# Leaving out the state products of each head's first chunk in a gated delta rule layer, with a loop body of eight slots in place of four

## The chip, the cores and the metric

One core of a Trainium2 chip runs the whole program. The metric is the device time in microseconds (us) from start to end of one launch; for the kernel before there are three timed runs and one profiled execution.

## The reference

A layer of linear attention with a gated delta rule, followed by a layer norm, a linear layer and a second layer norm. Batch 2, sequence 1024, model width 256; 16 key heads and 32 value heads of width 128 (each key head serves two value heads). What the change touches is the recurrence over the sequence:

```python
state0 = zeros((batch, heads, DK, DV))
def step(state, inp):
    q_t, k_t, v_t, g_t, b_t = inp
    state = state * exp(g_t)[..., None, None]
    kv_mem = einsum('bhkv,bhk->bhv', state, k_t)
    delta = (v_t - kv_mem) * b_t[..., None]
    state = state + k_t[..., None] * delta[..., None, :]
    out = einsum('bhkv,bhk->bhv', state, q_t)
    return (state, out)
```

Ahead of it come the projections to q, k, v and z, a causal convolution with four taps and silu over q, k and v, and the norm of q and k; behind it a root-mean-square norm of `out` times `norm_w`, a product with silu(z), the output projection, `x + attention`, the layer norm, the linear layer with a scaled weight and a bias, `x + linear`, and the layer norm again. All is float32.

## The kernel before

The recurrence is done in chunks of 128 positions: 8 chunks for each of the 16 key heads, so 128 items, each with U = 4 units (2 batches by 2 value heads). Within a chunk the recurrence is a triangular system. Its matrix `mp[:, r, u, 0]` and the masked query-key product `mp[:, r, u, 1]` are made from k, q and the decays; the inverse of the 16 x 16 blocks on its diagonal is worked out by GpSimd (POOL) with one row at a time, and put together to the inverse of the 128 x 128 matrix by TensorE (PE) in the steps `n`, `sq`, `x`, `w`, `xo`. The state enters in three places: `times_state(5, 0, ...)` is key times state, subtracted from the values on VectorE (DVE) into `dl`; `times_state(7, 1, ...)` is query times state, scaled by ScalarE (ACT) into `os`; and at the end the state is scaled and `kd` times `ys` is added to it (`units(15, ...)` on PE, four operations at L801 on DVE). The name "bank" in a row is one of the eight PSUM banks.

Each engine has a program of its own and waits for the others by semaphores that count up; nothing but the written order and these waits sets when something is done. The program is software-pipelined by hand: in slot t an engine works on item t+3 (projections, convolution, `mp`), on item t+2 (diagonal blocks), t+1 (inverse, first steps) and t (the rest, output). Three slots run ahead of the loop with the later items left out. Then `slots` builds the loop: over the heads, within it over 2 laps, and in the body four slots, r = 0 to 3. A buffer of item t is number t mod 4 of a ring of four, so four slots are a natural body. Here slot 0 to slot 7 mean the slot of a head's chunk 0 to 7 (t mod 8); chunk 0 starts from a zero state, which the kernel before gets by setting two of the scale factors in `sc` of each first chunk to zero, so that the body is the same for every chunk.

PE's order in a slot: query-state product (L344, by the helper `times_state`), projections of k and q for item t+3 (L338), `x` (L389, L390), key-state product (L344), transposes of the output of item t-1 (L489), `w` (L401), two value projections (L338), `xo` (L416), projection z (L424), y (L332, from `dl`), `n` (L357), output product (L332, from `mp`), transposes of k and q (L452), update product (L332, from `kd`), `out_project` of item t-1 (L497), key-key and key-query products (L468), `sq` (L357), transposes of v (L482).

The SyncE (SP) queue carries the diagonal blocks to GpSimd and back through DRAM: when DVE has ended the four `mp` of a slot (L829), it issues `m_rows` (L249), `from_lanes` with the blocks solved meanwhile (L256), `lanes` (L261), eight writes of `tu` (L269), and eight writes that zero the blocks in `mp` (L276). PE waits before y for all eight `tu` (`blocks_out`), for the zeroing of the slot before, for `dl`, `uf` and `og`, and before `out_project` for DVE's sum into `os` (`d_o`, L797), since `out_project` writes the same bank that this sum reads. Weights `wh` (once a head, on the ACT queue) and `wo` are loaded in the loop.

## Time and profile before

| what | us |
|---|---|
| median of 3 runs | 2421.88 |
| lowest, highest | 2420.01, 2425.53 |
| profiled execution | 2422.48 |
| its span, first to last instruction | 2420.5 |
| PE matmul busy | 2342.5 (97%) |
| DVE busy | 2071.6 (86%) |
| ACT busy | 1806.6 (75%) |
| POOL busy | 1707.3 (71%) |

The profile is of one execution. Matmuls overlap in PE's pipeline, so that a row of a timeline that merges several of them runs to the end of the last; the distance from the start of one group to the start of the next is what the group costs. An fp32 matmul stands as two records, and a weight load (PEld) as two also. "Idle before" is time in which the engine did nothing, put down to what ended it; "issue" means that nothing in the profile ended it. The mean granted clock of TensorE over the span is 0.994 of full speed.

### The profile page before, as it was taken

The page shows a single profiled execution, that of the slowest core. Times are in us where ns is not written, and L with a number is a line of the kernel's source. Part 1 is how long each engine was busy: PE and PEld are TensorE (multiplying, and loading weights), DVE is VectorE, ACT ScalarE, POOL GpSimd, SP SyncE. Part 2 cuts the span into 40 slices and gives each one's busy share as a digit, 9 for nine tenths or more (in the row PEclk, how much of TensorE's full clock was granted, in tenths as well). Part 3 has the DMA queues.
Part 4 walks back from the last instruction along what each step waited for, and adds up shares of the span by engine and source line. Part 5 has one row for each costly group of instructions (what it writes and reads, how often), then busy time and mean ns, then how long its engine had stood idle before and what let it go on. Part 6 is the DMA issues. An engine that isn't in the chain of part 4 may idle for free.

```text
span 2420.5 us, 79972 instructions
## 1 busy us (share of the span) xinstructions
PE 2342.5 (97%) x23918; PEld 1960.2 (81%) x23918; DVE 2071.6 (86%) x5470; ACT 1806.6 (75%) x6234; POOL 1707.3 (71%) x4565
## 2 busy tenths in 40 slices
PE   4799999999999999999999999999999999999996
PEld 3588888888888888888888888888888888888885
DVE  3788888888888888888888888888888888888888
ACT  1577777777777777777777777777777777777772
POOL 0677777777777777777777777777777777777774
PEclk9999999999999999999999999999999999999998
DMA  3122222212222221221222112221222212121121
GB/s 135 44 40 54 47 50 49 51 41 47 50 50 51 45 56 37 50 51 45 56 43 57 37 45 56 44 56 42 55 41 44 56 41 58 43 54 42 41 58 38
DMA packets 406620, 120.91 MB, mean 50 GB/s; under 512 B 307064, under 2 KB 384712, under 8 KB 406344
## 3 DMA queue, kind: packets, MB, share of 16 engines
q1 hardware_dynamic: 401992, 103.76, 19.5%
q10 hardware_dynamic: 4608, 16.91, 2.2%
q8 instruction: 9, 0.15, 0.0%
q14 instruction: 11, 0.09, 0.0%
HBM read 71.35 MB, written 44.90 MB: 48 GB/s over the span
## 4 chain that ended last, share of the span: by engine, by line
PE 91%; ACT 4%; DVE 2%; issue 1%; DMA 1%; POOL 1%; SPq 0%; POOLq 0%; DVEq 0%; ACTq 0%
PE bank L338 20%; PE bank L332 16%; PE bank L344 10%; PE bank L424 10%; PE bank L497 9%; PE bank L468 5%; PE bank L357 3%; ACT ys L572 3%; PE bank L401 3%; PE bank L416 3%; PE bank L482 3%; PE bank L389 3%; PE bank L452 2%; PE bank L489 2%; PE bank L305 1%
## 5 line engine op out<-in xcount | busy, mean ns | idle before, releaser
L959 POOL TENSOR_TENSOR tl<-tl,prod 32x14 f32<-32x14 f32 (+6 forms) x1820 | 530.1, 291 | 142.6
L955 POOL TENSOR_TENSOR prod<-lanes,tl 32x14 f32<-32x14 f32 (+6 forms) x1820 | 508.2, 279 | 132.5
L338 PE MATMUL bank<-xw,wh 128*128 (+1 forms) x2096 | 524.1, 392 | 8.7 <-DVE mp L829 4.5
L338 PEld LDWEIGHTS bank<-xw,wh 128*128 128x128 f32 x2096 | 388.8, 191 | 77.5 <-DVE mp L829 5.4
L754 DVE SCALAR_TENSOR_TENSOR cv<-bank,wh,cv 128x256 f32<-128x256 f32 x786 | 356.0, 481 | 94.4 <-ACT cv L567 89.6
L754 DVE SCALAR_TENSOR_TENSOR ckq<-bank,wh,ckq 128x256 f32<-128x256 f32 x786 | 344.4, 479 | 32.8 <-ACT ckq L567 17.0
L567 ACT ACTIVATE ckq<-bank,wh 128x256 f32<-128x256 f32 x262 | 124.3, 474 | 248.9 <-PE bank L338 248.9
L942 POOL TENSOR_TENSOR tl<-lanes,cst 32x256 f32<-32x256 f32 x130 | 109.3, 841 | 272.4 <-DMA lanes<-m_rows 272.4
L344 PE MATMUL bank<-state,kq 128*128 128x256 f32 x1024 | 278.1, 394 | 0.9
L424 PE MATMUL bank<-xw,wh 128*128 (+1 forms) x1048 | 260.9, 390 | 0.0
L497 PE MATMUL bank<-wo,og 128*128 128x256 f32 x1032 | 244.2, 379 | 0.9 <-DVE og L836 0.9
L829 DVE SCALAR_TENSOR_TENSOR mp<-bank,bp,dec 128x256 f32<-128x256 f32 x524 | 216.6, 476 | 0.0
L572 ACT ACTIVATE uf<-bank 64x256 f32<-64x256 f32 x512 | 194.0, 379 | 27.1 <-PE bank L390 20.9
L801 DVE SCALAR_TENSOR_TENSOR state<-state,si,bank 128x128 f32<-128x128 f32 x512 | 143.6, 342 | 82.3 <-PE bank L332 82.3
L424 PEld LDWEIGHTS bank<-xw,wh 128*128 128x128 f32 x1048 | 187.0, 188 | 30.7
L927 POOL TENSOR_TENSOR gm<-gr,cst 128x512 f32<-128x512 f32 x131 | 166.5, 1271 | 59.8 <-DMA gr<-g_rows 54.4
L567 ACT ACTIVATE cv<-bank,wh 128x256 f32<-128x256 f32 x262 | 124.2, 474 | 108.2 <-PE bank L338 108.2
L497 PEld LDWEIGHTS bank<-wo,og 128*128 128x128 f32 x1032 | 186.2, 190 | 21.1 <-issue 1.1
L344 PEld LDWEIGHTS bank<-state,kq 128*128 128x128 f32 x1024 | 174.2, 190 | 26.3 <-issue 4.4
L651 ACT ACTIVATE os<-os,rstd 128x128 f32<-128x128 f32 x512 | 163.6, 390 | 38.5 <-POOL rstd L952 38.5
L647 ACT ACTIVATE dec<-gm,si 128x128 f32<-128x128 f32 x524 | 167.0, 399 | 0.0
L332 PE MATMUL bank<-ys,mp 128*128 128x128 f32 x1024 | 148.3, 288 | 8.0
(135 smaller groups left out, 5529.5 us busy)
## 6 DMA issues: line engine op xcount, KB each, us to landing
gr<-g_rows SPq DMA_DIRECT2D x132, 256.0 KB, 3.2
m_rows<-mp SPq DMA_DIRECT2D x130, 256.0 KB
mp<-cst SPq DMA_DIRECT2D x1040, 4.0 KB, 1.8
tu<-from_lanes SPq DMA_DIRECT2D x1032, 8.0 KB, 1.7
wh<-wall ACTq DMA_DIRECT2D x16, 776.0 KB, 4.5
from_lanes<-tl SPq DMA_DIRECT2D x258, 32.0 KB
lanes<-m_rows SPq DMA_DIRECT2D x130, 32.0 KB, 1.9
wo<-wout ACTq DMA_DIRECT2D x16, 256.0 KB, 2.6
```

The source lines that it names most:

```text
L332: last = nc.tensor.matmul(bank(g, U, P)[:, u], left(u), right(u), start=True, stop=True)
L338: last = nc.tensor.matmul(bank(g, NB, WIN), w[:, n, k, :], xw[:, cx, k, :, :], start=k == 0, stop=k == KT - 1)
L344: last = nc.tensor.matmul(bank(g, NB, 2 * P)[:, b], kq[:, r3, b, n, :], state[:, b].rearrange("p v d -> p (v d)"), start=True, stop=True)
L424: last = nc.tensor.matmul(zb[:, v], w[:, 4 + v, k, :], xw[:, cx, k, :, TAPS - 1:WIN], start=k == 0, stop=k == KT - 1)
L497: last = nc.tensor.matmul(bank(22, NB, HID)[:, b], og[:, NV * b + v], wo[:, v, :], start=v == 0, stop=v == NV - 1)
L567: nc.scalar.activation(dst, bank(g, NB, WIN)[:, :, 0:P], ACT.Copy, scale=taps[:, TAPS * n:TAPS * n + 1]).then_inc(a_tap, 1)
L572: nc.scalar.activation(dst, src, ACT.Copy, scale=scale).then_inc(done, 1)
L647: nc.scalar.activation(dec[:, u], gm[:, u], ACT.Exp, bias=si[:, r1, 0, u:u + 1]).then_inc(a_dec, 1)
L754: nc.vector.scalar_tensor_tensor(dst, bank(g, NB, WIN)[:, :, i:i + P], taps[:, TAPS * n + i:TAPS * n + i + 1], dst, ALU.mult, ALU.add).the ...
L829: nc.vector.scalar_tensor_tensor(mp[:, r1, u], bank(20, 4, P)[:, 2 * (u // NV):2 * (u // NV) + 2], bp[:, u:u + 1], bc(dec[:, u], 1, 2), AL ...
L955: nc.gpsimd.tensor_tensor(part, bc(lanes[:, j, j + 1:], 2, j), bc(tl[:, 0, j, 0:j], 1, n), ALU.mult).then_inc(g_step, 1)
L959: nc.gpsimd.tensor_tensor(tl[:, 0, j + 1:, 0:j], tl[:, 0, j + 1:, 0:j], part, ALU.subtract).then_inc(g_step, 1)
```

## The change

The loop over the laps goes, and the body has the eight slots of a head, with its chunk number known when the program is built. In slot 0 (`has_state` false) the query-state and key-state products, the four `dl` and the four scaled copies to `os` are left out; y takes the values `vt` in place of `dl`, with the other sign at ACT's copy `ys`; DVE copies the output product to `os` in place of adding to it, and copies the update product to `state` in one operation in place of four scaled additions. In slot 7 (`has_next` false) the update product and the four state operations are left out, and in slot 4 the `kd` that only these would use. Semaphore counts are adapted (`with_state`, `updates`), the conditions on the lap around the two weight loads go, and the zeroing of the two factors ahead of the loop goes too. The ring of buffers stays at four.

```diff
+NEWHEAD = NC - AHEAD
+        def with_state(kh, c):
+            return kh * (NC - 1) + c
+        def updates(kh, c):
+            return kh * (1 + U * (NC - 2)) + 1 + U * (c - 1)
         def slots(eng, body):
             for t in range(-AHEAD, 0):
-                body(t, t % RING, t + AHEAD, None)
+                body(t, t % NC, t + AHEAD, None)
             with eng.Fori(0, KH) as kh:
-                with eng.Fori(0, NC // RING) as lap:
-                    for r in range(RING):
-                        body(kh * NC + lap * RING + r, r, lap * RING + r + AHEAD, (kh, lap))
+                for c in range(NC):
+                    body(kh * NC + c, c, c + AHEAD, kh)
...
 # PE
+                has_state, has_next = do3 and r > 0, do3 and r < NC - 1
-                if do3:
-                    pe.wait_ge(d_s, U * m3 + 1)
+                if has_state:
+                    pe.wait_ge(d_s, updates(loop, r))
                     times_state(7, 1, p_qs)
...
-                    pe.wait_ge(d_kd, m1)
...
-                    times_state(5, 0, p_ks)
+                    if has_state:
+                        times_state(5, 0, p_ks)
...
-                    pe.wait_ge(d_dl, 4 * (m3 + 1))
+                    if has_state:
+                        pe.wait_ge(d_dl, U * with_state(loop, r))
...
-                    units(11, p_y, lambda u: uf[:, u, 0:P], lambda u: dl[:, u])
+                    units(11, p_y, lambda u: uf[:, u, 0:P], (lambda u: dl[:, u]) if has_state else (lambda u: vt[:, r3, u]))
...
-                if do3:
-                    pe.wait_ge(a_o1, 4 * (m3 + 1))
+                if has_next:
+                    if has_state:
+                        pe.wait_ge(a_o1, U * with_state(loop, r))
                     units(15, p_up, lambda u: kd[:, r3, u], lambda u: ys[:, u])
...
 # ACT
                 if steady and r == 1:
-                    with act.If(loop[1] < 1):
-                        act.wait_ge(p_wo, m3)
-                        act.dma_start(wo[:], wout[loop[0]]).then_inc(in_wo, 16)
+                    act.wait_ge(p_wo, m3)
+                    act.dma_start(wo[:], wout[loop]).then_inc(in_wo, 16)
...
-                if do3:
+                if has_state:
                     act.wait_ge(p_ot, m3 + 1)
-                    act.wait_ge(p_qs, m3 + 1)
+                    act.wait_ge(p_qs, with_state(loop, r))
                     for u in range(U):
                         nc.scalar.activation(os_[:, u], bank(7, U, P)[:, u], ACT.Copy,
                                              scale=si[:, r3, 2, u:u + 1]).then_inc(a_o1, 1)
+                if do3:
                     copy(uf[top, :, HB:P], by_unit(part(6, top, 1, 2)), p_xo, a_xo, m3)
...
-                if steady and r == 0:
-                    with act.If(loop[1] > 0):
-                        act.dma_start(wh[:], wall[loop[0] + 1]).then_inc(in_w, 16)
+                if steady and r == NEWHEAD - 1:
+                    act.dma_start(wh[:], wall[loop + 1]).then_inc(in_w, 16)
...
 # DVE
-                if do3:
-                    dve.wait_ge(p_ks, m3 + 1)
+                if has_state:
+                    dve.wait_ge(p_ks, with_state(loop, r))
                     dve.wait_ge(a_vt, U * (m3 + 1))
                     for u in range(U):
                         nc.vector.scalar_tensor_tensor(dl[:, u], bank(5, U, P)[:, u], si[:, r3, 2, u:u + 1],
                                                        vt[:, r3, u], ALU.mult, ALU.subtract).then_inc(d_dl, 1)
...
+                if has_state:
+                    dve.wait_ge(a_o1, U * with_state(loop, r))
                     nc.vector.tensor_tensor(os_[:], os_[:], bank(14, U, P), ALU.add).then_inc(d_o, 1)
-                    dve.wait_ge(p_up, m3 + 1)
+                elif do3:
+                    nc.vector.tensor_copy(os_[:], bank(14, U, P)).then_inc(d_o, 1)
+                if has_next:
+                    dve.wait_ge(p_up, with_state(loop, r) + 1)
+                if has_next and not has_state:
+                    nc.vector.tensor_copy(state[:].rearrange("p b v d -> p (b v) d"), bank(15, U, P)).then_inc(d_s, 1)
+                elif has_next:
                     for u in range(U):
                         s_u = state[:, u // NV, u % NV]
...
+                if (r + AHEAD) % NC != NC - 1:
...                 # wait for wk and p_qkt, then kd, as before
-                    add_output(m3, loop[1] * RING + r)
+                    add_output(m3, r)
```

The start of the loop body on PE, from the branch into the loop to y: `bank7` and `bank5` from `state` are the query-state and key-state products, `vn` is `x`, `os` the transposes. Before:

```order
L175 ISA
L344 MATMUL bank7<-state,kq 128x256 x2
L158 REGISTER_ALU
L338 ISA
L338 MATMUL bank2<-xw,wh 128x262
...
L390 MATMUL bank6<-vn 64x64
L344 MATMUL bank5<-state,kq 128x256 x2
L489 MATMUL bank0<-cst,os 128x128 x4
...
L332 MATMUL bank3<-dl,uf 128x128 x4
```

and in the changed kernel:

```order
L183 ISA
L347 MATMUL bank2<-xw,wh 128x262 x2
L159 REGISTER_ALU
...
L398 MATMUL bank6<-vn 64x64
L500 MATMUL bank0<-cst,os 128x128 x4
...
L442 ISA
L341 MATMUL bank3<-vt,uf 128x128 x4
```

Both products from `state` are gone, and the projection and the transposes move up to where they stood. The end of slot 7 on PE, behind `n`; `ys,mp` is the output product, `ys,kd` the update product, `wo,og` is `out_project`. In the kernel before, this is in every slot:

```order
L332 MATMUL bank6<-ys,mp 128x128 x4
L452 MATMUL bank1<-cst,kq 128x128 x4
L332 MATMUL bank7<-ys,kd 128x128 x4
L497 MATMUL bank6<-wo,og 128x256 x4
L468 MATMUL bank4<-kq 128x256 x2
```

and in the changed kernel, in the last slot of the body:

```order
L341 MATMUL bank6<-ys,mp 128x128 x4
L462 MATMUL bank1<-cst,kq 128x128 x4
L508 MATMUL bank6<-wo,og 128x256 x4
L479 MATMUL bank4<-kq 128x256 x2
```

`out_project` moves up to the place of the update product, four transposes behind the output product, whose bank 6 it overwrites.

## Rows read from the trace of the kernel before

**Rows 1.** The page: busy time, and the chain of waits by engine.

```profile
PE 2342.5 (97%) x23918; PEld 1960.2 (81%) x23918; DVE 2071.6 (86%) x5470; ACT 1806.6 (75%) x6234; POOL 1707.3 (71%) x4565
...
PE 91%; ACT 4%; DVE 2%; issue 1%; DMA 1%; POOL 1%; SPq 0%; POOLq 0%; DVEq 0%; ACTq 0%
```

**Rows 2.** Timeline of PE over a head boundary: start, us, engine, line, operation, count.

```profile
948.18 1.06 PE L332 MATMUL bank<-ys,kd 128*128 128x128 f32 x8
949.07 1.89 PE L497 MATMUL bank<-wo,og 128*128 128x256 f32 x8
...
953.09 1.13 PE L344 MATMUL bank<-state,kq 128*128 128x256 f32 x4
954.05 1.93 PE L338 MATMUL bank<-xw,wh 128*128 x8
955.91 0.27 PE L389 MATMUL bank<-vn 64*64 64x64 f32 x2
...
956.53 1.13 PE L344 MATMUL bank<-state,kq 128*128 128x256 f32 x4
957.50 0.60 PE L489 MATMUL bank<-cst,os 128*128 128x128 f32 x4
...
963.04 1.05 PE L332 MATMUL bank<-dl,uf 128*128 128x128 f32 x8
...
962.83 1.07 PEld L332 LDWEIGHTS bank<-dl,uf 128*128 128x128 f32 x8
```

**Rows 3.** Timelines of DVE and ACT in the same stretch.

```profile
947.94 0.69 DVE L797 TENSOR_TENSOR os<-os,bank 128x512 f32<-128x512 f32 x1
...
950.85 0.15 DVE L815 SCALAR_TENSOR_TENSOR var<-sso,eq 128x4 f32<-128x4 f32 x1
...
952.36 1.65 DVE L829 SCALAR_TENSOR_TENSOR mp<-bank,bp,dec 128x256 f32<-128x256 f32 x4
...
954.35 0.85 DVE L773 TENSOR_TENSOR vn<-tu,bank 64x256 f32<-64x256 f32 x2
...
950.47 0.20 ACT L641 ACTIVATION_READ_ACCUMULATOR junk<-os 128x1 f32 x1
```

**Rows 4.** SyncE's queue, same stretch, and the landing of `tu`.

```profile
954.04 0.40 SPq L249 DMA_DIRECT2D m_rows<-mp  x1
...
957.45 3.65 SPq L269 DMA_DIRECT2D tu<-from_lanes  x8
...
DMA to landing us min/median/max: 1.5/1.8/1.9
```

**Rows 5.** Waits of PE's weight loads, whole run: total us, times, longest.

```profile
PEld bank L344 <- issue: 4.4, 15, 0.3
```

**Rows 6.** Queues (packets, MB, share): kind instruction in 100-170 us; all in 170-2390.

```profile
q8 instruction: 6, 0.10, 0.6%
q14 instruction: 7, 0.06, 0.3%
...
q1 hardware_dynamic: 379875, 89.42, 19.1%
q10 hardware_dynamic: 4464, 16.65, 2.3%
```

**Rows 7.** Busy time and counts in the eight slots of one head.

```profile
953.09:1094.85 141.76, 141.26 (x1471) 118.66 (x1472) 123.90 (x328) 110.37 (x385) 103.70 (x280) 1.00 0.22 48
```

**Rows 8.** Waits for `tu`, whole run; loads and `tu` issues of slots 1, 3.

```profile
PEld bank L332 <- DMA tu<-from_lanes: 1.2, 3, 0.5
...
127.55 0.97 PEld L332 LDWEIGHTS bank<-dl,uf 128*128 128x128 f32 x8 [0.33 <-DMA tu<-from_lanes]
...
122.17 4.01 SPq L269 DMA_DIRECT2D tu<-from_lanes  x8
...
163.41 0.74 PEld L332 LDWEIGHTS bank<-dl,uf 128*128 128x128 f32 x6 [0.54 <-DMA tu<-from_lanes]
...
157.75 4.17 SPq L269 DMA_DIRECT2D tu<-from_lanes  x8
```

More of the change, by code:

```diff
@@ L358, in quarters @@
                     last.then_inc(done, 1)
-                if do3:
-                    pe.wait_ge(d_s, U * m3 + 1)
+                if has_state:
+                    pe.wait_ge(d_s, updates(loop, r))
                     times_state(7, 1, p_qs)
-                if steady and r == 1:
-                    pe.wait_ge(in_w, loop[0] * 16 + loop[1] * 16 + 16)
+                if steady and r == NEWHEAD:
+                    pe.wait_ge(in_w, loop * 16 + 32)
                 elif not steady and t == -AHEAD:
@@ L461, in body @@
                     if r == 1:
-                        pe.wait_ge(in_wo, loop[0] * 16 + 32)
+                        pe.wait_ge(in_wo, loop * 16 + 32)
                     out_project(m3)
@@ L558, in body @@
                 m1, mb, m2, m3 = t + AHEAD, t + 2, t + 1, t
-                r1, rb, r3 = (r + AHEAD) % RING, (r + 2) % RING, r
+                r1, rb, r3 = (r + AHEAD) % RING, (r + 2) % RING, r % RING
                 do2, do3 = steady or t + 1 >= 0, steady
+                has_state = do3 and r > 0
                 taps = wh[:, WCOLS:WSLOT]
@@ L615, in body @@
                 if do3:
-                    copy(ys[:], bank(11, U, P), p_y, a_y, m3, -1.0)
+                    copy(ys[:], bank(11, U, P), p_y, a_y, m3, -1.0 if has_state else 1.0)
                 act.wait_ge(d_cv0, m1 + 1)
@@ L665, in _ @@
         def _(dve):
-            nc.vector.memset(state[:], 0.0).then_inc(d_s, 1)
             nc.vector.memset(zs[:, RING - 1], 0.0).then_inc(d_acc, 1)
@@ L730, in _ @@
             dve.wait_ge(pre_a, 9)
-            first = sc[:, 0:ITEMS].rearrange("p (k c) n u -> p c k n u", c=NC)[:, 0]
-            for n in (2, 4):
-                step(nc.vector.memset(first[:, :, n, :], 0.0))
             def body(t, r, cx, loop):
@@ L737, in body @@
                 m1, m2, m3 = t + AHEAD, t + 1, t
-                r1, r3 = (r + AHEAD) % RING, r
-                e2 = (r + 1) % 2
-                do2, do3 = steady or t + 1 >= 0, steady
+                r1, r3 = (r + AHEAD) % RING, r % RING
+                do3 = steady
+                has_state, has_next = do3 and r > 0, do3 and r < NC - 1
                 taps = wh[:, WCOLS:WSLOT]
@@ L766, in body @@
                     dve.wait_ge(pre, 1)
-                    dve.wait_ge(pre_d, 19)
+                    dve.wait_ge(pre_d, 17)
                     dve.wait_ge(rows_via, 32)
@@ L783, in body @@
                                                        vt[:, r3, u], ALU.mult, ALU.subtract).then_inc(d_dl, 1)
+                if do3:
                     gate(m3, (r + RING - 1) % RING)
@@ L817, in body @@
                 nc.vector.tensor_tensor(wk[:], bp[:], si[:, r1, 3, :], ALU.mult).then_inc(d_wk, 1)
-                dve.wait_ge(d_wk, m1 + 1)
-                dve.wait_ge(p_qkt, m1 + 1)
-                nc.vector.tensor_tensor(
-                    kd[:, r1].rearrange("p (b v) d -> p b v d", b=NB), bc(bank(17, 4, P)[:, 0:NB], 2, NV),
-                    bc(by_batch(wk[:]), 3, P), ALU.mult).then_inc(d_kd, 1)
+                if (r + AHEAD) % NC != NC - 1:
+                    dve.wait_ge(d_wk, m1 + 1)
+                    dve.wait_ge(p_qkt, m1 + 1)
+                    nc.vector.tensor_tensor(
+                        kd[:, r1].rearrange("p (b v) d -> p b v d", b=NB), bc(bank(17, 4, P)[:, 0:NB], 2, NV),
+                        bc(by_batch(wk[:]), 3, P), ALU.mult).then_inc(d_kd, 1)
                 if do3:
-                    add_output(m3, loop[1] * RING + r)
+                    add_output(m3, r)
                 dve.wait_ge(p_kk, m1 + 1)
@@ L912, in body @@
                 m1, mb, m3 = t + AHEAD, t + 2, t
-                r1, rb, r3 = (r + AHEAD) % RING, (r + 2) % RING, r
+                r1, rb, r3 = (r + AHEAD) % RING, (r + 2) % RING, r % RING
                 if steady or mb >= 0:
```

3 lines of the change are left out of this document (1 added, 2 removed).

## The prediction, made before the changed kernel had run

> **What bounds the kernel now.** I read the page's shares first, then the chain of waits, the PE timeline over a head boundary, the waits, and last the DMA queues. The page says PE 97% busy, and the chain that ended last is PE for 91% of the span [rows 1]. So each slot is a row of matmuls with hardly a gap. What is to be seen next is how close the other limits lie. In the timeline of PE [rows 2], slot 0 of head 6 begins at 953.09 with the query-state product (L344), the key-state product follows at 956.53, and the product y (L332, from `dl`) begins at 963.04. The SyncE queue has its own chain in the same slot: it issues `m_rows` at 954.04, right when DVE's four `mp` end (952.36 + 1.65 = 954.01) [rows 3, 4], then `from_lanes`, `lanes`, and eight writes of `tu`, the last of them 0.43 us before 957.45 + 3.65, at 960.67. A `tu` write lands 1.5 to 1.9 us after its issue, 1.8 in the middle [rows 4]: at about 962.4. y waits for that landing (`blocks_out`) and PE starts it at 963.04, so this second path has only 0.6 us of room here, and in a slot inside a head, which is shorter by the idle time below, only 0.3 to 0.4. That is the number on which everything turns.
>
> **The change part by part.** *The matmuls left out.* Slot 0 loses the query-state product (954.05 - 953.09 = 0.96 us of PE) and the key-state product (957.50 - 956.53 = 0.97); slot 7 loses the update product (949.07 - 948.18 = 0.89) [rows 2]. Together 2.82 us a head, 45.1 us over 16 heads, if nothing else ended a wait.
>
> *Slot 7.* With the update product gone `out_project` is next, but it waits for `d_o`, DVE's sum into `os` (same PSUM bank), which ends at 947.94 + 0.69 = 948.63 [rows 3]. It can start near 948.7 instead of 949.07: 0.37 us, not 0.89. DVE drops its four state updates and the wait before them, but its `var` needs ScalarE's last sum of squares, which ends at 950.47 + 0.20 = 950.67 [rows 3]; `var` ran at 950.85, so DVE gains about 0.1, and `mp` with it ends near 953.9.
>
> *Slot 0.* The SyncE chain starts from the end of `mp` and none of the removed work lies on it: `tu` is landed at 962.4 - 0.1 = 962.3. PE on its own, without the key-state product, would be there sooner: `vn` ends at 954.35 + 0.85 - 0.1 = 955.1, and from there L389, L489, L401, four projections and z are 963.04 - 955.91 - 0.97 = 6.2 us, so 961.3, and an estimated 0.3 for ScalarE's copies out of the bank that the next projection needs. So y starts at 962.3 and gains 963.04 - 962.3 = 0.7 us against the same slot of before. Of it 0.3 is the idle time of the loop boundary: the page of waits has PE's weight load L344 waiting 4.4 us in 15 times for issue [rows 5], which is the end of the inner and outer loop, once a head; one loop in place of two removes the second branch and the setting of a register. The rest, 0.4, is what comes back of 2.82. Sum: 15 x 0.3 + 16 x 0.4 = 10.9 us less.
>
> *DVE and ScalarE work left out* (four `dl`, four scaled copies, a copy in place of four updates, one `kd` in slot 4) is no path of its own: DVE's time in slots 1 to 6 is behind PE, where [rows 1] has it 86% busy against 97%. I count it at nothing; its bounds are 0 and, if every DVE saving moved `mp`, 0.6 us a head more.
>
> *The length of the code.* The body of before is four slots, that of after eight. In 100 to 170 us, when the body is run for the first time, 6 packets of 16 KB (0.10 MB on q8, which I take for PE's) and 7 of 8 KB (0.06 MB on q14) of kind "instruction" are moved; from 170 to 2390 the queue table has no such row [rows 6]. So four slots stay in the engines' buffers. One head holds 1471 + 1472 PE instructions [rows 7], that is, by 6 packets for half of them, 12 packets or nearly 200 KB. No row tells how much the buffers hold. I take it that they don't hold eight slots, since what was loaded in 100 to 170 us is close to what was run, and nothing of the code behind the loop was loaded during it. Then all of it is loaded again each head: some 24 to 26 packets, 400 in the run.
>
> The Trainium skill (Runtime: NRT & Kernel Launch, "Instruction fetch mechanics") gives the buffer as 2048 instructions on PE and 512 on the others, refilled in blocks, and says that a taken branch out of the window forces a fetch before execution goes on. By this PE (about 3000) and POOL can't stay resident. The same section calls the refill of straight code mostly hidden; by that the next term would be zero, 2418 in place of 2436. The trace agrees with the first, as far as it shows four slots resident, and speaks against the second.
>
> *What a refill costs while it runs beside the SyncE chain.* The only slots of before that run during refills are the first four, and only there does y wait for `tu`: 1.2 us in 3 times, of the whole run [rows 8]. With the instruction packets beside them the eight `tu` issues took 4.01 and 4.17 us instead of 3.65 [rows 4, 8], and the weight load of y stood idle for 0.33 and 0.54. A load usually begins 0.2 us before its matmul (962.83 against 963.04 [rows 2]), so the matmuls came 0.13 + 0.34 = 0.5 us late at the least, 0.87 at the most. I take 0.6 for four slots. Over 32 - 1 such stretches: 18.6 us. Bounds: 0, and 1.2 x 31 = 37.
>
> *The branch back.* At the end of a head the first block of the loop must be loaded before anything can issue. No row of before shows such a stall. From below it is nothing, since PE has cover. Without the query-state product, the boundary's 0.3 and slot 7's 0.37, PE could start its projections at 953.09 - 0.67 = 952.4; they take 955.91 - 954.05 = 1.86 us and aren't needed done before `vn` (955.1), so 0.9 us may pass. After that y has 0.7 more, since it waits for `tu` until 962.3 and PE's own way ends at 961.6. PE's sequencer also reads some way ahead of the matmuls, by what no row shows; I put 0.6 on it, and have a cover of 2.2 us. From above: the longest landing of a small DMA (1.9) plus the block itself, (0.6% of 16 x 70 us) / 6 = 1.1 us [rows 6], is 3.0 us; twice that if the next block comes only after it, 6.0. I take 2.6 us, 0.4 over the cover, 16 times: 6.4 us. Bounds 0 and (6.0 - 2.2) x 16 = 61.
>
> **Sum.** The profiled execution took 2422.5 us, 0.6 over the median of the three. 2422.5 - 10.9 + 18.6 + 6.4 = 2436.6; against the median, 2436.
>
> **The rivals.** (1) *All removed PE time comes back.* For it: PE's 97%. Against it: `d_o` and `tu` above. 2421.9 - 45.1 - 4.5 = 2372. Chance 0.03. (2) *The eight slots stay in the buffers, or refills are hidden,* and only the wait for `tu` limits the gain: 2421.9 - 10.9 = 2411. For it: the one-pass loading of before, and that lap one is also the start of the pipeline, which could explain its waits. Against: the `tu` issues were slow exactly where the packets ran. Chance 0.22. (3) *Reloaded, but the stall at the branch stays within the cover and the collisions at half the price:* 2421.9 - 10.9 + 9 = 2420. Chance 0.13; it is the case of no change. (4) *The branch stall is long:* two blocks in turn, near 5 us on PE, decides from a stall over 2.2 us. 2421.9 - 10.9 + 18.6 + 2.8 x 16 = 2474. Nothing in the trace excludes it. Chance 0.09. The forecast, refill plus a short stall, has 0.53 with an own range of 2424 to 2458.
>
> **How the numbers follow.** A measurement of this kernel tells 0.2%, 4.8 us, from no change. Faster than 2417: rivals 1 and 2 and a little of 3, 0.28. Within it: most of 3 and the low edge of the forecast, 0.14. Slower: the rest, 0.58. The range must take in rival 2 (2411) with some room and leaves out rival 1 and most of 4: 2404 to 2468.
>
> **What would show it.** In the profile of after: rows of kind "instruction" of about 200 packets of 16 KB and 200 of 8 KB in the DMA queues (rival 2 wants some 20 in all). PE's weight load L341 (y) waiting for `tu<-from_lanes` in many slots, not 3 times, and in slot 0 of every head. At the head boundary an idle time of PE before the first projection of 1 us or more, "issue". In slot 7 `out_project` waiting for DVE's `os` by about 0.5 us. PE's busy time less by about 45 us and its share near 94%. I am wrong in the main step if the instruction rows stay at some 20 packets; wrong in the price if they are there and y hardly waits for `tu`; wrong in the first part if slot 0 is shorter by more than 1.5 us.

## The result, and the profile after

| | us |
|---|---|
| before, median of 4 runs (lowest, highest) | 2422.7 (2420.01, 2425.53) |
| after, median of 4 runs (lowest, highest) | 2524.53 (2520.61, 2528.67) |
| ratio | 1.0422, 95% interval 1.0410 to 1.0435 |
| span of the profiled execution, before and after | 2420.5 and 2518.6 |
| mean granted clock of TensorE, before and after | 0.994 and 0.979 |

The change makes the kernel 102 us slower. The forecast had the direction, with 2436, but its range ended at 2468.

First the page of after: the busy times and the chain, which answer to [rows 1], and the rows of kind "instruction" of the queue table, which answer to [rows 6].

```profile
PE 2351.3 (93%) x23662; PEld 1937.9 (77%) x23662; DVE 2037.4 (81%) x5275; ACT 1789.7 (71%) x6170; POOL 1689.9 (67%) x4565
...
q8 instruction: 224, 3.67, 0.6%
q14 instruction: 287, 2.35, 0.4%
...
PE 55%; DMA 10%; DVE 9%; SPq 9%; issue 7%; ACT 5%; POOL 4%; POOLq 0%; DVEq 0%; ACTq 0%
```

PE was 91% of the chain and is 55%; DMA, SyncE's queue and DVE have taken the rest, and 7% of the span is "issue", that is, nothing that the profile shows. The code is loaded again and again: 224 packets of 16 KB and 287 of 8 KB, where before had 9 and 11 in the whole run. And PE is busy for 2351.3 us, 9 more than before, although 2.8 us of matmuls a head were taken out. So something else makes the matmuls' own records longer.

The waits, answering to [rows 5] and [rows 8]. Columns: engine, tile and line, what ended the wait, us in total, times, longest. The weight load (PEld) comes ahead of its matmul and so shows the longer idle time; the row of PE is what the array itself lost.

```profile
PEld bank L347 <- issue: 65.7, 27, 4.3
PEld bank L341 <- DMA tu<-from_lanes: 53.2, 65, 1.9
PEld bank L508 <- DVE os L803: 10.8, 16, 0.7
...
PE bank L347 <- issue: 57.9, 16, 4.1
PE bank L341 <- DMA tu<-from_lanes: 27.1, 40, 1.4
PE bank L508 <- DVE os L803: 7.0, 16, 0.4
```

L347 is the first projection after the end of the loop, L341 is y, L508 is `out_project`. PE's idle time is 2518.6 - 2351.3 = 167.3 us against 2420.5 - 2342.5 = 78.0 before, 89.3 more; the three rows of PE sum to 92.0.

The head boundary on PE, which answers to [rows 2]. Columns of a timeline: start, length, engine, line, operation, out<-in, how many are merged, and in brackets the idle time ahead and what ended it.

```profile
1130.31 1.99 PE L508 MATMUL bank<-wo,og 128*128 128x256 f32 x8 [0.44 <-DVE os L803]
...
1133.73 0.65 PE L493 MATMUL bank<-cst,vch 128*128 128x128 f32 x4
1138.18 3.61 PE L347 MATMUL bank<-xw,wh 128*128 128x262 f32 x8 [3.80 <-issue]
...
1143.85 2.01 PE L347 MATMUL bank<-xw,wh 128*128 128x262 f32 x8 [0.16 <-ACT uf L584]
...
1148.23 0.94 PE L341 MATMUL bank<-vt,uf 128*128 128x128 f32 x7
```

The same stretch on SyncE's queue [rows 4]:

```profile
1135.52 0.39 SPq L257 DMA_DIRECT2D m_rows<-mp  x1
...
1140.30 3.69 SPq L277 DMA_DIRECT2D tu<-from_lanes  x8
```

And on DVE [rows 3]:

```profile
1133.84 1.66 DVE L842 SCALAR_TENSOR_TENSOR mp<-bank,bp,dec 128x256 f32<-128x256 f32 x4
1138.88 0.42 DVE L775 TENSOR_TENSOR vn<-tu,bank 128x256 f32<-128x256 f32 x1 [3.39 <-issue]
```

Two things are to be seen. After the last transposes (1133.73 + 0.65 = 1134.38) PE does nothing for 3.80 us, and DVE nothing for 3.39 between `mp` and `vn`, both for "issue": I read it as the code of the next head not being there, which pe8 below bears out. Then eight projection matmuls take 3.61 us where the same eight took 1.93 before [rows 2]. The windows of the same stretch say why (columns: stretch and its length, PE busy, granted clock, DMA share, GB/s):

```profile
1134.90:1138.30 3.40, 0.12 (x1) 1.00 0.34 82
1138.50:1141.80 3.30, 3.30 (x11) 0.50 0.25 40
1141.80:1145.10 3.30, 3.14 (x42) 0.99 0.19 17
```

Right behind the idle time the granted clock is 0.50, the lower of the two levels (1.2 GHz in place of 2.4), and then comes back. At this boundary nobody waits for `tu`: its last write is issued before 1140.30 + 3.69 = 1143.99 and y starts at 1148.23.

The distance from the end of one y to the end of the next, averaged over the heads but the first, is the measure that I use from here on. In before it is 17.72 in each slot and 18.04 over the boundary. The columns are the slot in which the first of the two y stands; "head" is the sum of eight.

| kernel | 0 | 2 | 4 | 6 | 7 (boundary) | head |
|---|---|---|---|---|---|---|
| before | 17.72 | 17.72 | 17.72 | 17.72 | 18.04 | 142.1 |
| after | 18.32 | 18.71 | 18.15 | 18.43 | 21.83 | 148.6 |

Slots 1, 3 and 5 are 17.72 or 17.73 in both. So 6.5 us a head have come, 3.8 at the boundary and 2.7 in slots 0, 2, 4 and 6. The experiments take these two apart.

### The profile page after: what moved, and what is told of

Read it like the earlier page. It is cut to its first block, busy times and chain, and to the rows that moved or that the text cites. A ratio compares the mean times of both kernels' runs of the same rounds, so it can differ in the third digit from the quotient of the medians.

```text
span 2518.6 us, 77762 instructions
## 1 busy us (share of the span) xinstructions
PE 2351.3 (93%) x23662; PEld 1937.9 (77%) x23662; DVE 2037.4 (81%) x5275; ACT 1789.7 (71%) x6170; POOL 1689.9 (67%) x4565
## 4 chain that ended last, share of the span: by engine, by line
PE 55%; DMA 10%; DVE 9%; SPq 9%; issue 7%; ACT 5%; POOL 4%; POOLq 0%; DVEq 0%; ACTq 0%
PE bank L341 13%; PE bank L347 12%; SPq L277 7%; PE bank L433 6%; PE bank L508 5%; PE bank L353 4%; DMA from_lanes<-tl 4%; DMA tu<-from_lanes 4%; DVE mp L842 3%; ACT ys L584 3%; PE bank L479 2%; PE bank L462 2%; PE bank L366 2%; PE bank L397 2%; PE bank L425 2%
## 5 line engine op out<-in xcount | busy, mean ns | idle before, releaser
L972 POOL TENSOR_TENSOR tl<-tl,prod 32x14 f32<-32x14 f32 (+6 forms) x1820 | 521.9, 287 | 142.6
L347 PE MATMUL bank<-xw,wh 128*128 128x262 f32 x2096 | 547.7, 405 | 66.3 <-issue 57.9
L968 POOL TENSOR_TENSOR prod<-lanes,tl 32x14 f32<-32x14 f32 (+6 forms) x1820 | 499.9, 275 | 134.7 <-POOL tl L972 2.6
L347 PEld LDWEIGHTS bank<-xw,wh 128*128 128x128 f32 x2096 | 400.9, 197 | 143.4 <-issue 65.7
L433 PE MATMUL bank<-xw,wh 128*128 128x256 f32 x1048 | 262.5, 392 | 0.0
L508 PE MATMUL bank<-wo,og 128*128 128x256 f32 x1032 | 245.9, 381 | 7.9 <-DVE os L803 7.0
L353 PE MATMUL bank<-state,kq 128*128 128x256 f32 x896 | 242.0, 393 | 0.0
L433 PEld LDWEIGHTS bank<-xw,wh 128*128 128x128 f32 x1048 | 188.4, 189 | 30.9
L508 PEld LDWEIGHTS bank<-wo,og 128*128 128x128 f32 x1032 | 186.3, 191 | 31.7 <-DVE os L803 10.8
L965 POOL TENSOR_TENSOR rstd<-var,mhalf 128x4 f32<-128x4 f32 x128 | 130.1, 1017 | 117.0 <-DVE var L827 116.6
L353 PEld LDWEIGHTS bank<-state,kq 128*128 128x128 f32 x896 | 152.4, 190 | 19.1
L341 PE MATMUL bank<-ys,mp 128*128 128x128 f32 x1024 | 148.3, 288 | 8.0
```

The lines of the kernel that those rows point to most:

```text
L341: last = nc.tensor.matmul(bank(g, U, P)[:, u], left(u), right(u), start=True, stop=True)
L347: last = nc.tensor.matmul(bank(g, NB, WIN), w[:, n, k, :], xw[:, cx, k, :, :], start=k == 0, stop=k == KT - 1)
L353: last = nc.tensor.matmul(bank(g, NB, 2 * P)[:, b], kq[:, r3, b, n, :], state[:, b].rearrange("p v d -> p (v d)"), start=True, stop=True)
L433: last = nc.tensor.matmul(zb[:, v], w[:, 4 + v, k, :], xw[:, cx, k, :, TAPS - 1:WIN], start=k == 0, stop=k == KT - 1)
L508: last = nc.tensor.matmul(bank(22, NB, HID)[:, b], og[:, NV * b + v], wo[:, v, :], start=v == 0, stop=v == NV - 1)
L968: nc.gpsimd.tensor_tensor(part, bc(lanes[:, j, j + 1:], 2, j), bc(tl[:, 0, j, 0:j], 1, n), ALU.mult).then_inc(g_step, 1)
```

## Is it the length of the code, and whose

My theory after the result: a body that doesn't fit in an engine's instruction buffer costs a stall at the loop's end and packets beside the SyncE chain; the arithmetic left out has little to do with the loss. The rival: the new dependences (out_project after `os`, y after `vt`) or the new order cost the time. Seven kernels do the whole work of before and have the body of some engines written out for eight slots. The edit is the same in all, a flag of `slots`, given for PE in `pe8`, for DVE, ACT and POOL in `rest8`, for all five engines in `all8`, and for one engine in `dve8`, `act8`, `pool8` and `sp8` (SyncE):

```diff
-        def slots(eng, body):
+        def slots(eng, body, wide=False):
...
+                if wide:
+                    for c in range(NC):
+                        body(kh * NC + c, c % RING, c + AHEAD, (kh, c // RING))
...
-            slots(pe, body)
+            slots(pe, body, wide=True)
```

In `rest8`, `all8` and `act8` ScalarE's two conditions on the lap become conditions of the program text (`if loop[1] == 0:` in place of `act.If`).

**all8.**

> The kernel before with all its work, but the loop body of every engine written out for the eight slots of a head (one loop in place of two). Theory A (the length of the code costs the time: reload at the branch back, and packets of code beside the tu writes): about 224 + 290 instruction packets, PE idle some 4 us at each of 15 head boundaries, y waiting for tu in some 60 slots; 2525 to 2550 us, that is not faster than the changed kernel. Theory B (the omission itself brings new waits, the eight slots are harmless): within 10 us of 2418, since only the 0.3 us of the second branch go. Theory C (mine before the run: stall of 2.6 us, 0.6 us of collisions per four slots): 2440 to 2450.

**pe8.**

> All the work of before, eight slots written out on PE alone, the other engines keep four. Theory A: about 224 packets of 16 KB and hardly any of 8 KB; PE's branch takes 4 to 4.5 us against 0.2, so 3.8 to 4.2 us a head, and some 1 to 2 us a head from packets beside the tu writes: 2500 to 2520. Rival (the stall of DVE, ScalarE and GpSimd decides, PE's is covered by PE's queue): under 2450.

**rest8.**

> All the work of before, eight slots written out on DVE, ScalarE and GpSimd, four on PE and SyncE. Theory A: some 290 packets of 8 KB, 16 KB ones as before (9); DVE's vn comes 3 to 3.5 us late once a head and PE waits for it; collisions under 1 us a head: 2465 to 2490. Rival (only PE's branch matters): 2420 to 2435.

Measured:

| kernel | median | ratio (95% interval) | 0 | 2 | 4 | 6 | boundary | 16 KB, 8 KB packets |
|---|---|---|---|---|---|---|---|---|
| all8 | 2509.51 | 1.0362 (1.0343 to 1.0381) | 17.90 | 18.07 | 18.06 | 17.97 | 22.79 | 224, 288 |
| pe8 | 2497.37 | 1.0312 (1.0293 to 1.0331) | 17.83 | 17.81 | 17.77 | 17.84 | 22.68 | 225, 11 |
| rest8 | 2444.68 | 1.0094 (1.0076 to 1.0113) | 17.80 | 17.92 | 17.75 | 18.00 | 18.93 | 9, 287 |

The waits of PE's weight load and matmul in pe8 (L351 is the first product of the body, L339 is y):

```profile
PEld bank L351 <- issue: 47.6, 15, 3.5
PEld bank L339 <- DMA tu<-from_lanes: 11.5, 34, 1.1
...
PE bank L351 <- issue: 44.1, 15, 3.3
```

In all8:

```profile
PEld bank L351 <- issue: 50.0, 15, 3.6
PEld bank L339 <- DMA tu<-from_lanes: 24.9, 54, 1.0
```

In rest8, with the first instructions of DVE's and GpSimd's body:

```profile
DVE vn L778 <- issue: 17.9, 15, 1.4
PEld bank L339 <- DMA tu<-from_lanes: 15.8, 46, 0.6
...
POOL nkr L926 <- issue: 28.5, 15, 2.1
```

What follows: with no arithmetic left out and no dependence changed, the longer code alone costs 3.6%, 88 of the 102 us. As the main cause the rival is out. PE's code is the larger part (75 us): at the boundary its weight load is idle for 47.6 / 15 = 3.2 us, in each head. The other three together cost 23 us, less than I had expected; y's wait for `tu` appears there too, 46 times. With all written out (+88) the parts nearly add up (75 + 23 = 98).

Left over is a riddle: all8 computes everything and is 15 us faster than after, where I had expected that it would not be faster. I come back to it with pad20.

**dve8, act8, pool8, sp8** ask which of the three it is, and whether writing out a body costs anything by itself when it fits.

> The kernel before with VectorE's body alone written out for the eight slots of a head (full work, all other engines with four). Theory: DVE's 460 recorded instructions a head, plus its waits, don't stay in its buffer, although they are fewer than ScalarE's 498 and GpSimd's 564. In the kernel with all three written out the 8 KB queue moved 294 packets where before has 18 in that count, 276 more or 17 a head; shared by length DVE's part is 5.2 a head, so about 100 packets here, and the time about 0.2 to 0.4% (5 to 10 us) over before. Rival: DVE's body stays, the packets are GpSimd's and ScalarE's: 18 packets and the time of before within 0.1%.

> The kernel before with ScalarE's body alone written out for eight slots. Theory: it is loaded again each head, about 5.6 packets a head, 18 + 90 = about 108 in the run, and its cost is hidden as long as ScalarE is not waited for: 0 to +0.2% of time. Rival: nothing is loaded again (18 packets, time of before), or ScalarE's refills hold up the copies that PE's projections wait for, +0.5% or more.

> The kernel before with GpSimd's body alone written out for eight slots. Theory: most of what the three bodies cost together (+22 us) comes from here, since GpSimd is the only one of the three whose branch is followed by an idle time of 2.5 us, and its normalisation factors and solved blocks lie ahead of DVE's vn and of the tu writes: about 18 + 100 packets, +0.4 to +0.7% (10 to 16 us), the slot over the head boundary near 18.7 us. Rival: the cost is that of packets of all three beside the tu writes, then GpSimd's share is a third, +0.3% (7 us), and the boundary slot stays within 0.2 of 18.04.

> A control: the kernel before with SyncE's body alone written out for eight slots, 234 recorded instructions a head, less than what DVE and ScalarE have in four slots. Theory (only a body that doesn't fit is loaded again, writing it out costs nothing by itself): 18 packets of 8 KB as before and 0.999 to 1.001 of its time. Rival: any loop written out to eight slots loads again or delays the tu chain at the boundary: about 18 + 40 packets and +0.2% or more.

| kernel | median | ratio (95% interval) | slots that changed | 8 KB packets | recorded instructions of its body, 4 and 8 slots |
|---|---|---|---|---|---|
| dve8 | 2431.47 | 1.0042 (1.0025 to 1.0059) | boundary 18.73 | 103 | 237 and 460 |
| act8 | 2424.20 | 1.0012 (1.0003 to 1.0022) | slot 2, 17.90 | 103 | some 255 and 498 |
| pool8 | 2424.85 | 1.0012 (1.0002 to 1.0022) | slot 6, 17.88; boundary 18.09 | 103 | 285 and 564 |
| sp8 | 2421.07 | 0.9996 (0.9986 to 1.0005) | none | 12 | 120 and 234 |

The queue row of dve8 and of the control sp8:

```profile
q14 instruction: 103, 0.84, 0.1%
```

```profile
q14 instruction: 12, 0.10, 0.0%
```

And the waits of dve8, then of pool8:

```profile
DVE vn L778 <- issue: 15.4, 15, 1.2
PEld bank L396 <- issue: 53.6, 128, 1.1
```

```profile
POOL nkr L926 <- issue: 28.2, 15, 2.1
PEld bank L396 <- issue: 43.7, 128, 0.3
```

The control holds: a body that fits costs nothing. The other three load 92 packets more each, in equal parts, although DVE's body is shorter than GpSimd's by a fifth. But my order was wrong. I had given GpSimd the largest part, since its stall is the longest (28.2 / 15 = 1.9 us), and it costs 3 us; DVE's stall is 1.0 us and costs 10. The two rows of L396, which is PE's product from `vn`, show the reason: in dve8 PE's weight load there has 53.6 - 43.7 = 9.9 us more to wait, in pool8 nothing (its 43.7 is what before has there too). `vn` is the first thing that DVE does in a slot and PE wants it soon; GpSimd's `nkr` has slack. The stall of a loop's end costs what the first instruction of the body is waited for, not its length.

## What the arithmetic left out is worth

**skip4** leaves the same products out on PE but keeps the body of four slots: PE jumps over them by a condition on the lap. DVE, ACT and POOL do all they did before (the factors are zero in the first chunk, so that what stands in the bank doesn't count). Since PE no longer signals the products, ScalarE's wait for them goes and DVE waits for the transposes (`p_ot`) in their place; one matmul ahead of the loop gives the bank a content. noqk and noall below have the same edits.

```diff
+                def unless_first(work):
+                    if r == 0:
+                        with pe.If(loop[1] > 0):
+                            work()
+                    else:
+                        work()
...
-                    times_state(7, 1, p_qs)
+                    unless_first(query_state)
...
-                    times_state(5, 0, p_ks)
+                    unless_first(lambda: times_state(5, 0, None))
...
+                if do3 and r == RING - 1:
+                    with pe.If(loop[1] < 1):
+                        update()
```

> The four-slot body of before; PE alone leaves out the two state products in slot 0 and the update product in slot 7, by a branch on the lap, DVE and ScalarE still do their part (times a factor of zero). So the omission without the longer code. My step (only 0.4 us a head comes back, because out_project waits for DVE's sum and y for the tu writes): 6 us less, from which the cost of four branches a lap is to be taken, 2414 to 2422; PE waits for tu in slot 0 of every head. Rival (all removed PE time comes back): 2375 to 2385.

Measured: 2418.24 (2416.65 to 2419.86, 11 runs), ratio 0.9985, interval 0.9976 to 0.9994. The boundary is 17.47 (before 18.04), slot 3 is 17.85 (between these two y stand the conditions whose work is done, and they cost 0.13), the rest 17.72. PE's timeline over the boundary:

```profile
946.14 1.05 PE L333 MATMUL bank<-dl,uf 128*128 128x128 f32 x8
...
949.82 1.99 PE L512 MATMUL bank<-wo,og 128*128 128x256 f32 x8 [0.34 <-DVE os L811]
...
963.60 1.16 PE L333 MATMUL bank<-dl,uf 128*128 128x128 f32 x8 [0.61 <-DMA tu<-from_lanes]
```

Of 2.82 us of matmuls taken out 0.57 come back, and the rows name what takes the rest: `out_project` waits for `os`, y for `tu`, as the prediction had it. Of 16 x 0.57 = 9 us only 3.5 show in the time: the conditions take 2 us, and in the profiled execution the first y of the run ends 3.5 us later than in before (114.3 against 110.8), which no run here explains.

**flatskip4** is skip4 with PE's two loops made one of 32 laps, to win the loop boundary's 0.3 us as well.

```diff
+            with eng.Fori(0, KH * NC // RING) as n:
+                lap = n % (NC // RING)
+                kh = n // (NC // RING)
+                for r in range(RING):
+                    body(n * RING + r, r, lap * RING + r + AHEAD, (kh, lap))
```

> As skip4, and PE's two nested loops are one loop over the 32 laps, with head and lap worked out from its counter, so that the second branch and its register moves at a head's end go. If the 0.3 us of idle time at each head boundary is the nested loop: 3 to 5 us less than skip4, 2413 to 2416. Rival (the arithmetic on the counter costs as much in every lap): 2418 to 2425.

Measured: 2418.76 (2415.56 to 2420.41, 11 runs), the same ratio 0.9985 and the same interval; boundary 17.41. The 3 to 5 us that I had expected over skip4 aren't there, presumably because y waits for `tu` there anyway.

**noqk** and **noall** ask how far the limit of `tu` reaches, by taking products out of every slot of the four-slot kernel: noqk the query-state and key-state product (their banks keep old contents, so the output lacks the state's part in `dl` and `os`), noall the update product as well.

```diff
-                    times_state(7, 1, p_qs)
...
-                    times_state(5, 0, p_ks)
...
-                    units(15, p_up, lambda u: kd[:, r3, u], lambda u: ys[:, u])
```

> The four-slot kernel before with the query-state and key-state products left out in every slot (DVE and ScalarE still read the banks; the output is therefore not the layer's). Tests the first step apart from code length. My step (y waits for the eight tu writes, which land 8.3 us after mp's end, and 9.0 us pass from there to the next mp): a slot becomes 17.3 in place of 17.72 us, 0.43 less, 2365 to 2370, and PE waits for tu in all 128 slots. Rival (the removed PE time, 1.83 us a slot, comes back): about 2190.

> As noqk, and the update product left out in every slot too (output not the layer's). My step: out_project then waits for DVE's sum into os and DVE's var for ScalarE, so only 0.1 to 0.35 us more a slot come back: 2320 to 2355. Rival: 0.89 us more a slot, 2250 or less.

Measured: noqk 2397.28, ratio 0.9897 (0.9879 to 0.9915), slots 17.54; noall 2375.34, ratio 0.9807 (0.9789 to 0.9825), slots 17.32 to 17.45. From the waits of noqk (PE's busy time is 92% there):

```profile
PE bank L333 <- DMA tu<-from_lanes: 71.2, 128, 2.4
...
PEld bank L339 <- DVE mp L827: 57.3, 98, 2.8
```

With 1.9 us of matmuls gone from each slot, the slot is shorter by 0.18. y waits for `tu` in all 128 slots, and the projections wait for DVE's `mp`. I had expected more than twice the gain (about 0.43 a slot). My reading, which no run isolates: I had counted the room between PE and `tu` once, but the `mp` from which the chain starts hangs on y of the slot before, so that chain and slot shorten together only as far as DVE's and SyncE's part allows. noall, expected at 2355 or less, missed by 20; its own step, the update product, brought 0.17 us more a slot, within the 0.1 to 0.35 that I had given it. The limit is thus even nearer than the 0.3 to 0.4 us that I read from [rows 2, 4].

## Where a packet falls

**pad20** is after with five small matmuls (20 instructions) ahead of PE's loop. They do nothing for the layer; they only shift where in the body the block boundaries of the code lie.

```diff
+            for _ in range(5):
+                nc.tensor.matmul(ps[7][:, 0:16], ones, flat(gall)[:, 0:16], start=True, stop=True)
```

> The changed kernel with five small products more on PE ahead of the loop (20 instructions, under 1 us), which move the places in the loop body at which PE enters a new block of 256 instructions. Theory A (a packet of code that falls among the tu writes, 3 to 7 us after mp's end, delays their landing by 1.1 us, one that falls at 2.4 us by 0.5): with the boundaries at the offsets of all8, tu lands 8.8 us after mp on average in the slots with packets and not 9.4, so about 0.5 us x 4 a head less, 25 to 35 us: 2490 to 2500. Rival (the longer waits come from the omission itself, such as y reading vt or the shorter slot 0): 2524, as the changed kernel.

Measured: 2482.49 (2481.36 to 2485.45, 4 runs), ratio 1.0253, interval 1.0238 to 1.0269: 42 us less than after with the same work, more than I had hoped for. Slots 0, 2, 4, 6: 17.99, 18.09, 17.73, 18.00; boundary 20.99. Head: 146.0, against 148.6 of after and 148.0 of all8.

y's weight load waits for `tu` for 23.5 us in all, where it was 53.2 in after:

```profile
PEld bank L343 <- DMA tu<-from_lanes: 23.5, 51, 2.1
```

The trace has the start of each packet. In the heads but the first, PE loads 208 packets of 16 KB. In all8, pe8 and pad20 69 to 74 of them begin 2 to 3 us after the end of a slot's `mp` and at most 5 between 3 and 9 us. In after only 14 do, and 60 begin between 3 and 8 us after it, which is when the eight `tu` writes are under way. Three slots side by side, all with the chain of SyncE from `m_rows` on. First after, slot 2 of head 7 without a packet (from 1175.39) and slot 3 of that head with one (from 1193.10), each with y's weight load behind it:

```profile
1175.39 0.39 SPq L257 DMA_DIRECT2D m_rows<-mp  x1
...
1178.69 3.63 SPq L277 DMA_DIRECT2D tu<-from_lanes  x8
...
1183.85 1.07 PEld L341 LDWEIGHTS bank<-dl,uf 128*128 128x128 f32 x8
...
1193.10 0.40 SPq L257 DMA_DIRECT2D m_rows<-mp  x1
...
1196.42 5.06 SPq L277 DMA_DIRECT2D tu<-from_lanes  x8
...
1203.21 0.97 PEld L341 LDWEIGHTS bank<-dl,uf 128*128 128x128 f32 x8 [1.67 <-DMA tu<-from_lanes]
```

The queue table of after between 1196.0 and 1198.6 has the packet:

```profile
q8 instruction: 1, 0.02, 3.0%
```

Then pad20, the same slot 3:

```profile
1178.82 0.40 SPq L257 DMA_DIRECT2D m_rows<-mp  x1
...
1182.14 4.42 SPq L277 DMA_DIRECT2D tu<-from_lanes  x8
...
1187.83 0.97 PEld L343 LDWEIGHTS bank<-dl,uf 128*128 128x128 f32 x8 [0.58 <-DMA tu<-from_lanes]
```

Its queue table has the packet between 1180.8 and 1182.4, that is, ahead of nearly all of the `tu` writes:

```profile
q8 instruction: 1, 0.02, 5.3%
```

From `m_rows` to y's load it is 1183.85 - 1175.39 = 8.46 us without a packet, 1187.83 - 1178.82 = 9.01 with one ahead of the `tu` writes, and 1203.21 - 1193.10 = 10.11 with one among them. (Packets of the 8 KB queue run in both of the last. A late y of slot 3 lengthens the distance that stands under 2 in the tables.) All slots say the same. In slots 2, 4 and 6, which have no packet beside the chain, the last `tu` lands 8.3 us after the end of `mp` in before, all8, pad20 and after alike. In slots 1, 3, 5 and 7 it is 8.3 in before, 8.6 in pe8, 8.7 in rest8, 8.8 in all8, 8.9 in pad20 and 9.4 in after.

This answers most of the riddle: after was slower than all8 because leaving out 38 of PE's 3073 recorded instructions a head (matmuls, weight loads and what the queue itself does) had shifted its block boundaries to a bad place, an accident of the change and no property of the arithmetic. The slots account for 1.8 of the 2.6 us a head that pad20 wins. The other 0.8 is at the boundary, where PE's idle time is 3.0 us on average in pad20 and 3.7 in after:

```profile
PE bank L349 <- issue: 46.8, 16, 3.2
```

So the stall too depends on the layout; why it does, no run tells. With the packets at like places (pad20 against all8, 27 us), what is left out is worth 2.0 us a head, 1.8 of it at the boundary. I take it that under a stall PE's own work is what is waited for: y of slot 0 waits for `tu` in neither, but in the first head of pad20.

**The clock, from the boundaries of pad20.** Among its 15 boundaries that I can compare, three have no stretch at half clock, six a short one and six one twice as long, in the same kernel:

| half clock behind the stall | boundaries | y to y, mean (range) |
|---|---|---|
| none | 3 | 19.43 (19.36 to 19.52) |
| short | 6 | 20.75 (20.63 to 20.98) |
| long | 6 | 21.75 (21.43 to 22.07) |

Two of them, in windows (columns as before): the boundary at 2143, without, and that at 1268, with a long one.

```profile
2143.30:2145.00 1.70, 0.03 (x1) 1.00 0.52 152
2145.00:2147.00 2.00, 2.00 (x8) 1.00 0.35 68
...
1268.20:1270.00 1.80, 0.00 (x0) 0.81 0.53 142
1270.00:1272.00 2.00, 1.92 (x5) 0.50 0.24 63
1272.00:1274.00 2.00, 2.00 (x8) 0.50 0.27 21
```

So the half clock costs 1.3 us when short and 2.3 when long. In all8, which also has boundaries of each kind (3, 7 and 5), it is 21.06, 22.76 and 23.89: 1.7 and 2.8. What PE did before is nearly the same in all: busy, then idle for about 3 us for "issue". The idle time was 3.01 us ahead of a boundary without a fall and 2.78 and 3.15 us ahead of one with it, so its length alone doesn't decide; what does, stays open here. In after all 15 boundaries have the fall, ten short and five long, and in pe8 too, with idle times from 2.7 us on; in before, rest8 and skip4, where PE isn't idle that long, none has.

The Trainium skill (TensorE: Matmul & The Clock Gate, Part 1) says that the gate lets pass either all or half of the clock pulses and that an idle array gets the half. The rows at 0.50 and 1.00 show these two levels. They also show the array idle for some 3 us and granted 1.00 all that time, in three boundaries of pad20 without any fall behind it.

## Why the prediction was wrong, point by point

- *What bounds the kernel.* Held. y waits for `tu` 65 times in after, 54 in all8, 128 in noqk. One sign missed: I had looked for that wait in slot 0 of every head, and after has it there in the first head only, since behind the stall `tu` is early; skip4, without the stall, has it in all 16. The room was read rightly in kind and somewhat too wide (noqk).
- *Slot 7:* `out_project` waits for DVE's `os`. Held: 10.8 us in 16 times, 0.68 each in the weight load and 7.0 / 16 = 0.44 in the matmul (I had said about 0.5).
- *Slot 0 and the sum of the gain, -10.9.* The mechanism held. Skip4, which has it without longer code, has 0.57 us a head from slots 7 and 0 together, where I had 0.7; that is 9 us, of which 3.5 show in the time. That the boundary's 0.3 could be won separately was wrong (flatskip4).
- *The code is loaded again, some 200 + 200 packets.* Held: 224 + 287. The Trainium skill (Runtime: NRT & Kernel Launch, "Instruction fetch mechanics") says that a taken branch to code outside the window forces a fetch before execution goes on; the packets and the 3.80 us at the boundary agree. It calls crossing a block in straight code mostly hidden: for PE's blocks alone that nearly agrees (pe8's slots inside a head are longer by 0.05 to 0.12 us), for after it doesn't (0.4 to 1.0 us in every second slot), and the measurement decides.
- *Refills beside the SyncE chain, 0.6 us per four slots (1.2 a head).* The mechanism held, the size was right for a layout in which PE's packets start ahead of the `tu` writes (all8: 17.90 + 18.07 + 18.06 + 17.97 - 4 x 17.72 = 1.1 a head; pad20 0.9), and wrong for that of after: 18.32 + 18.71 + 18.15 + 18.43 - 4 x 17.72 = 2.7 a head. My price came from lap one [rows 8], one sample of the packets' places, and I treated it as the price of a packet. Even my upper bound (37 us) was below 2.7 x 15 = 41.
- *The branch back, stall 2.6 us, cover 2.2, cost 0.4 a head (6.4 us).* **This is the step that failed most.** The boundary cost 21.83 - 18.04 = 3.8 us more. The idle time was 3.7 us on average, not 2.6: the branch's own record on PE lasts 4.4 us in the middle of 16, and 0.2 in before. It is 3.5 in pe8, where no other engine loads at the same time, 3.8 in all8, where all do, and 3.6 in pad20; so most of the difference goes with the layout and little with the other engines' loading. And the cover was not 2.2. What came back of it: the half clock cost after (10 x 1.3 + 5 x 2.3) / 15 = 1.6 us a head by pad20's prices and (10 x 1.7 + 5 x 2.8) / 15 = 2.1 by all8's; I take 1.8. Without it the boundary would be near 21.83 - 1.8 = 20.0, that is 2.6 above skip4's 17.47; and of 3.7 us idle 0.3 are the usual idle time of the boundary [rows 5]. So an estimated 3.4 - 2.6 = 0.8 were covered. That is near what PE has in hand at this place, by skip4's row (0.61 of idle time ahead of y). The terms that I had added to it, 0.9 for work ahead of `vn` and 0.6 for a sequencer that reads ahead, brought next to nothing: `vn` was itself late by 3.39 us, for "issue" too, and the idle time is that of the matmuls, so that any reading ahead is already in it.
- *The half clock.* Missing from the prediction altogether: before has none between 100 and 2380 us. It cost about 1.8 us a head, 27 in all. The mean clock gives an upper figure: (0.994 - 0.979) x 2518.6 = 38 us, part of which fell on idle time. It is also part of why PE's busy time didn't fall by the 45 us that I had named as a sign: skip4, with the same products gone, has 2314.5 us, 28 less than before, and after has 37 more than skip4. The clock isn't all of it, as rest8, without a fall at any boundary, has 2350.6.
- *Rivals.* Rival 4, the long stall (2474, chance 0.09), was nearest, and it was short for the same two reasons, clock and packet places. I had allowed an upper bound of 61 us for the stall and then cut the range at 2468 by its low chance.

The sum again, per head, forecast and measured: gain -0.7 and -0.6; packets beside the chain 1.2 and 2.7; stall over its cover 0.4 and 2.6; half clock 0 and 1.8. Together 0.9 and 6.5, and 6.5 x 15 = 98 us is nearly the difference of the two spans (2518.6 - 2420.5 = 98.1). The split of the boundary between stall and clock uses the price from other kernels, as after has no boundary without the fall; the sum of the two, and 2.7 for the slots, are measured directly.

That the length of the code is the cause is shown (all8, pe8, sp8 against before). That the place of PE's packets is what sets after apart from all8 is shown by pad20 as to its effect, since 20 instructions moved 42 us; it is one layout beside that of after. For the slots the mechanism, packets among the `tu` writes, is borne out by the packets' times and by the landings in all slots; for the 0.8 us at the boundary it stays open. How the transfers get in each other's way (which of 16 DMA engines, which queue) I didn't test.

The better version is the plain one: skip4, a body of four slots with jumps over the products, at 0.9985 of before (0.9976 to 0.9994). It beats after clearly and before by 3.5 us, which is next to nothing.

## What to carry to other kernels

Before writing out a loop body further, look at the rows of kind "instruction" in a steady stretch of the trace. If there are none and the longer body would bring some, price the loop's end first: each engine stalls there, and what that costs is how soon its first instruction is waited for, plus a stretch of slower matmuls behind a stall of PE. Where a chain of small DMAs bounds a slot, also ask where in the slot the packets would fall, and try a few shifts. And before removing work from a busy engine, find which wait ends just behind it: here only a fifth of the removed time could come back.

## What the runs showed of the hardware that I hadn't expected

- A loop's end whose target is loaded again keeps PE idle for 2.9 us (pe8), 3.1 (all8), 3.0 (pad20) or 3.7 (after) on average, and GpSimd 1.9 (pool8). DVE's `vn` is late by 1.0 when DVE alone has the long body (dve8); with all engines by 1.6 in all8, 2.9 in pad20 and 3.6 in after.
- After such a stall PE's granted clock fell to 0.50 in most boundaries, costing 1.3 to 2.8 us more, and in some of the same kernel it didn't.
- A body of 460 recorded DVE instructions is loaded again in each lap (92 packets of 8 KB more in the run), 285 of GpSimd are not; for PE 3073 a head are (pe8), while some 1560 a lap of before are not.
- With a 16 KB packet of PE and packets of the 8 KB queue among a chain of eight small writes their issue took 5.06 us in place of 3.63 (the slot shown), and 20 instructions of padding moved a kernel by 1.7%.
